# One completion wait of a token shift moved to its reader, and four low FP4 thresholds counted by two roundings to halves

### Which function is being tuned?

```python
def shift_tokens(t):                       # half of the channels come from the token before
    a, s = jnp.split(t, 2, -1)
    s = jnp.pad(s, ((0, 0), (1, 0), (0, 0)))[:, :-1]
    return jnp.concatenate([a, s], -1)

for i in range(6):                         # local layers, 16 heads of 64, windows of 32
    x = attn_layer(shift_tokens(x), Wqkv[i], q_scale[i], k_scale[i], Wo[i]) + x
    x = ffn_layer(shift_tokens(x), ln_g[i], ln_b[i], W1[i], b1[i], W2[i], b2[i]) + x

_GRID = jnp.array([0.0, 0.5, 1.0, 1.5, 2.0, 3.0, 4.0, 6.0])
_MID = jnp.array([0.25, 0.75, 1.25, 1.75, 2.5, 3.5, 5.0])

def fp4_quant_dequant(x):                  # blocks of 16 along the last axis
    xb = x.reshape(shape[:-1] + (shape[-1] // 16, 16))
    scale = jnp.maximum(jnp.max(jnp.abs(xb), axis=-1, keepdims=True) / 6.0, 1e-12)
    xn = xb / scale
    idx = jnp.searchsorted(_MID, jnp.abs(xn))
    return (_GRID[idx] * jnp.sign(xn) * scale).reshape(shape)

h = silu(fp4_linear(x, w_gate)) * fp4_linear(x, w_up)     # both factors of each product quantised
return fp4_linear(h, w_down)
```

### What does the change do?

In the local layers the three transfers of the last sequence's shift are issued as before, but SyncE no longer waits for them before it ends the attention block. The reader's own wait, in the feed-forward block, is unchanged.

In the FP4 quantisation the thresholds 0.25, 0.75, 1.25 and 1.75 are no longer counted one after the other. Adding and subtracting 1.5 * 2^22 rounds to a multiple of one half; a second rounding with an offset of 0.5 settles the ties the other way; the smaller of the two, capped at 2, is the value of the grid up to 2. Threshold 2.5 is added to it; 3.5 and 5.0 are counted as before. A buffer `odd` is new.

```diff
@@ shift_tokens
             sp.dma_start(dst[0:1, :, 64:128], src[P - 1:P, b, 0:4, 64:128]).then_inc(n, 16)
-            sp.wait_ge(n, so_far)
-            sp.sem_inc(S["passed"], 1)
+            if so_far is not None:
+                sp.wait_ge(n, so_far)
+                sp.sem_inc(S["passed"], 1)
@@ attention block, SyncE
                     def before_feed_forward(b):
                         sp.wait_ge(S["x_added"], count(b, 3) + 1)
-                        shift_tokens(sp, xsA[:, b], XA, b, "xa_loaded", shifted(b))
+                        shift_tokens(sp, xsA[:, b], XA, b, "xa_loaded", shifted(b) if b + 1 < B else None)
@@ fp4 (the three weight matrices)
+HALVES = 1.5 * 2 ** 22
+ODD_HALVES = HALVES + 0.5
     nc.vector.tensor_scalar(hi, ab, 5.0, 2.0, ALU.is_gt, ALU.mult)
-    step(nc.vector.tensor_scalar(lo, ab, 0.25, None, ALU.is_gt))
+    nc.vector.tensor_scalar(lo, ab, HALVES, HALVES, ALU.add, ALU.subtract)
+    step(nc.vector.tensor_scalar(odd, ab, ODD_HALVES, ODD_HALVES, ALU.add, ALU.subtract))
     nc.vector.scalar_tensor_tensor(out=hi, in0=ab, scalar=3.5, in1=hi, op0=ALU.is_gt, op1=ALU.add)
-    step(nc.vector.scalar_tensor_tensor(out=lo, in0=ab, scalar=0.75, in1=lo, op0=ALU.is_gt, op1=ALU.add))
-    nc.vector.scalar_tensor_tensor(out=hi, in0=ab, scalar=2.5, in1=hi, op0=ALU.is_gt, op1=ALU.add)
-    step(nc.vector.scalar_tensor_tensor(out=lo, in0=ab, scalar=1.25, in1=lo, op0=ALU.is_gt, op1=ALU.add))
-    step(nc.vector.scalar_tensor_tensor(out=lo, in0=ab, scalar=1.75, in1=lo, op0=ALU.is_gt, op1=ALU.add))
-    step(nc.vector.scalar_tensor_tensor(out=lo, in0=lo, scalar=0.5, in1=hi, op0=ALU.mult, op1=ALU.add))
+    step(nc.vector.scalar_tensor_tensor(out=lo, in0=lo, scalar=2.0, in1=odd, op0=ALU.min, op1=ALU.min))
+    step(nc.vector.scalar_tensor_tensor(out=lo, in0=ab, scalar=2.5, in1=lo, op0=ALU.is_gt, op1=ALU.add))
+    step(nc.vector.tensor_tensor(lo, lo, hi, ALU.add))
@@ last stage, VectorE, count(u)
                         nc.vector.tensor_scalar(hi, ab, 5.0, 2.0, ALU.is_gt, ALU.mult)
-                        step(nc.vector.tensor_scalar(lo, ab, 0.25, None, ALU.is_gt))
-                        for low, high in ((0.75, 3.5), (1.25, 2.5)):
-                            nc.vector.scalar_tensor_tensor(out=hi, in0=ab, scalar=high, in1=hi, op0=ALU.is_gt, op1=ALU.add)
-                            step(nc.vector.scalar_tensor_tensor(out=lo, in0=ab, scalar=low, in1=lo, op0=ALU.is_gt, op1=ALU.add))
-                        step(nc.vector.scalar_tensor_tensor(out=lo, in0=ab, scalar=1.75, in1=lo, op0=ALU.is_gt, op1=ALU.add))
+                        nc.vector.tensor_scalar(lo, ab, HALVES, HALVES, ALU.add, ALU.subtract)
+                        step(nc.vector.tensor_scalar(odd, ab, ODD_HALVES, ODD_HALVES, ALU.add, ALU.subtract))
+                        nc.vector.scalar_tensor_tensor(out=hi, in0=ab, scalar=3.5, in1=hi, op0=ALU.is_gt, op1=ALU.add)
+                        step(nc.vector.scalar_tensor_tensor(out=lo, in0=lo, scalar=2.0, in1=odd, op0=ALU.min, op1=ALU.min))
+                        step(nc.vector.scalar_tensor_tensor(out=lo, in0=ab, scalar=2.5, in1=lo, op0=ALU.is_gt, op1=ALU.add))
@@ last stage, VectorE, finish(u)
-                        step(nc.vector.scalar_tensor_tensor(out=lo, in0=lo, scalar=0.5, in1=part("one", u), op0=ALU.mult, op1=ALU.add))
+                        step(nc.vector.tensor_tensor(lo, lo, part("one", u), ALU.add))
```

More of the change, by code:

```diff
@@ L2415 @@
 DOWN = ((0, 128), (128, 128), (256, 96))
+HALVES = 1.5 * 2 ** 22
+ODD_HALVES = HALVES + 0.5
 def fp4(nc, v, step, src, out, t, signs_of, signs_ready):
     p, nb = src.shape[0], src.shape[1]
-    am, xn, ab, hi, lo = (t[k][0:p, 0:nb] for k in ("am", "xn", "ab", "hi", "lo"))
+    am, xn, ab, hi, lo, odd = (t[k][0:p, 0:nb] for k in ("am", "xn", "ab", "hi", "lo", "odd"))
     rc = t["rc"][0:p, 0:nb]
@@ L2471, in memory_and_fp4 @@
             raw = isb("raw", [P, 3, 32, QB]); wq = isb("wq", [P, 3, 32, QB])
-            t = {k: isb("t" + k, [P, 32, QB]) for k in ("xn", "ab", "hi", "lo", "sg")}
+            t = {k: isb("t" + k, [P, 32, QB]) for k in ("xn", "ab", "hi", "lo", "sg", "odd")}
             t.update({k: isb("t" + k, [P, 32]) for k in ("am", "rc")})
@@ L2747, in memory_and_fp4 @@
             tmp = {k: isb(k, [P, 2, 44, QB]) for k in ("xn", "ab", "sg", "ms")}
-            tmp.update({k: isb(k, [P, 1, 44, QB]) for k in ("one", "lo")})
+            tmp.update({k: isb(k, [P, 1, 44, QB]) for k in ("one", "lo", "odd")})
             tmp.update({k: isb(k, [P, 2, 44]) for k in ("am", "rc")})
@@ L2776, in memory_and_fp4 @@
             blocks_of = lambda u: 32 if u[0] == "x" else 44
-            part = lambda k, u: tmp[k][:, number[u] % 2 if k not in ("one", "lo") else 0, 0:blocks_of(u)]
+            part = lambda k, u: tmp[k][:, number[u] % 2 if k not in ("one", "lo", "odd") else 0, 0:blocks_of(u)]
             span = lambda k: slice(k * CH, (k + 1) * CH)
@@ L3062, in count @@
                     def count(u):
-                        hi, lo, ab = part("one", u), part("lo", u), part("ab", u)
+                        hi, odd, lo, ab = part("one", u), part("odd", u), part("lo", u), part("ab", u)
                         v.wait_ge(F["ab_ready"], number[u] + 1)
                         nc.vector.tensor_scalar(hi, ab, 5.0, 2.0, ALU.is_gt, ALU.mult)
-                        step(nc.vector.tensor_scalar(lo, ab, 0.25, None, ALU.is_gt))
-                        for low, high in ((0.75, 3.5), (1.25, 2.5)):
-                            nc.vector.scalar_tensor_tensor(out=hi, in0=ab, scalar=high, in1=hi, op0=ALU.is_gt, op1=ALU.add)
-                            step(nc.vector.scalar_tensor_tensor(out=lo, in0=ab, scalar=low, in1=lo, op0=ALU.is_gt, op1=ALU.add))
-                        step(nc.vector.scalar_tensor_tensor(out=lo, in0=ab, scalar=1.75, in1=lo, op0=ALU.is_gt, op1=ALU.add))
+                        nc.vector.tensor_scalar(lo, ab, HALVES, HALVES, ALU.add, ALU.subtract)
[3 more added lines that the diff above has]
+                        step(nc.vector.scalar_tensor_tensor(out=lo, in0=ab, scalar=2.5, in1=lo, op0=ALU.is_gt, op1=ALU.add))
                     def finish(u):
```

### Where does the old version spend its time?

One profiled execution on the slowest core, in us unless ns is written; L12 is line 12 of the kernel. 1 busy time (PEld: TensorE's weight loads), 2 busy tenths in 40 slices (PEclk: granted clock), 3 DMA queues, 4 the chain that ended last, 5 costly groups with the idle time before them and its releaser, 6 DMA issues. The chain is left out here.

```text
span 6056.3 us, 158309 instructions
## 1 busy us (share of the span) xinstructions
PE 4845.4 (80%) x66736; PEld 2886.7 (48%) x66736; DVE 4297.9 (71%) x6416; ACT 2312.6 (38%) x3178; POOL 3100.3 (51%) x1867
## 2 busy tenths in 40 slices
PE   4899689988998899889988998899846956852567
PEld 2556445544554455445544554455434644531345
DVE  4455389967996799679967997799742655525995
ACT  1344345534553455345534553455310422211232
POOL 4730067736773677357745774577433225773111
PEclk8899899999999999999999999999965977765665
DMA  3000000000000000000000000000034211233000
GB/s 113 1 4 2 24 13 9 9 23 13 9 9 23 12 10 9 23 12 10 9 23 10 11 9 23 10 12 9 24 116 184 53 50 54 86 77 57 1 1 15
DMA packets 225346, 175.62 MB, mean 29 GB/s; under 512 B 128012, under 2 KB 196638, under 8 KB 223006
## 3 DMA queue, kind: packets, MB, share of 16 engines
q1 hardware_dynamic: 198526, 127.81, 7.3%
q0 software_dynamic: 25856, 34.30, 2.2%
q10 hardware_dynamic: 288, 3.34, 0.1%
HBM read 103.01 MB, written 50.96 MB: 25 GB/s over the span
## 5 line engine op out<-in xcount | busy, mean ns | idle before, releaser
L1234 POOL TENSOR_TENSOR Lrn<-Lss,Lmhalf 128x16 f32<-128x16 f32 x384 | 1119.3, 2915 | 530.6 <-DVE Lss L1150 530.6
L990 PE MATMUL LpsT<-Luw,LxsT 128*32 128x512 f32 x6144 | 824.0, 607 | 57.6 <-issue 33.8
L1240 POOL TENSOR_TENSOR Lra<-Lra,Lrn 128x1024 f32<-128x1024 f32 x384 | 730.5, 1902 | 45.5 <-POOL Lrn L1234 30.4
L1081 ACT ACTIVATE LU<-LpsT 128x512 f32<-128x512 f32 x768 | 456.8, 595 | 539.8 <-PE LpsT L990 539.7
L1146 DVE TENSOR_REDUCE Lss<-Lsq 128x16 f32<-128x1024 f32 x384 | 466.5, 1215 | 153.1 <-ACT Lsq L1077 150.6
L1252 POOL TENSOR_TENSOR Lpr<-Lpr,Lrden 128x1024 f32<-128x1024 f32 x192 | 365.2, 1902 | 285.4 <-DVE Lrden L1212 285.4
L1168 DVE TENSOR_TENSOR Lra<-Lra,Lrb 128x1024 f32<-128x1024 f32 x384 | 468.9, 1221 | 6.6
L978 PE MATMUL LpsK<-Lwqk,LxsT 128*128 128x512 f32 x768 | 396.6, 640 | 45.9 <-ACT LkT L1098 32.8
L1011 PE MATMUL LpsU<-LkT,LqT 64*32 64x64 f32 x24576 | 425.2, 219 | 0.0
L978 PE MATMUL LpsQ<-Lwqk,LxsT 128*128 128x512 f32 x768 | 390.3, 632 | 37.3 <-ACT LqT L1086 15.5
L1011 PEld LDWEIGHTS LpsU<-LkT,LqT 64*32 64x32 f32 x24576 | 383.9, 109 | 63.2 <-issue 46.7
(11 more groups left out here) (589 smaller groups left out, 10069.8 us busy)
## 6 DMA issues: line engine op xcount, KB each, us to landing
Rtoep<-Kernels SPq DMA_DIRECT2D x32, 1024.0 KB
Lwqk<-L_ffn_Wqkv SPq DMA_DIRECT2D x7, 1024.0 KB, 5.0
Lxs<-XF SPq DMA_DIRECT2D x50, 128.0 KB
Lxs<-XF SPq DMA_DIRECT2D x50, 127.0 KB
LxsA<-LXA SPq DMA_DIRECT2D x48, 128.0 KB
LxsA<-LXA SPq DMA_DIRECT2D x48, 127.0 KB
BySlot<-L_ffn_c_empty SPq DMA_DIRECT2D x1, 5152.0 KB, 32.6
Cxb<-BySlot SPq DMA_DIRECT2D x16, 322.0 KB, 3.1
```

The lines of the kernel that those rows point to most:

```text
L990: m = nc.tensor.matmul(psT[32 * q:32 * q + 32, :], xsT[:, par, j, 32 * n:32 * n + 32], uw[:, q, :, :], start=True, stop=True, tile_positio ...
L1081: nc.scalar.activation(U[:, j, n, :], psT[:], ACT.Copy).then_inc(S["u_copied"], 1)
L1234: nc.gpsimd.tensor_tensor(rn[:, 16 * s:16 * s + 16], ss[:, 16 * s:16 * s + 16], mhalf[:, 16 * s:16 * s + 16], ALU.pow).then_inc(S["rn_read ...
L1240: nc.gpsimd.tensor_tensor(A, A, bcast(rn[:, 16 * s:16 * s + 16], 2, LD), ALU.mult).then_inc(S[nrm], 1)
```

### What were the times without the change?

| | |
|---|---|
| measured time, median of 3 | 6063.95 us (6062.76 to 6066.74) |
| the profiled execution's own time / span | 6058.17 us / 6056.3 us |
| busy share over the span: PE, DVE, ACT, POOL | 80%, 71%, 38%, 51% |
| mean granted TensorE clock | 0.876 of full speed |
| the six local layers | the third to the twenty-ninth slice of 40, roughly |
| last stage, recurrence and FP4 feed-forward | about 5640 to 5970 us |

### What was expected?

Block ends were taken as bound by SyncE's last shift, the last stage by VectorE (busy 305.34 of 330 us). Gains of 12.6 + 24 + 2.5 = 39 us gave 6025 us, range 6017 to 6038 us.

### What happened to the run time?

The edit saved 0.67% of the run time.

The changed kernel takes 6024.64 us (6021.53 to 6025.6, median of 4), the kernel before 6064.99 us in the same comparison. The ratio is 0.9933, with a 95% interval of 0.9916 to 0.995: 40 us, or 0.67%, faster.

What follows compares the result with a forecast made beforehand.

Steps and rivals of the forecast that it cites:

- The unit's price: Last stage's 24 units: two SCALAR_TENSOR_TENSOR fewer and one TENSOR_SCALAR more take 20.0 + 7.7 = 27.7 us off VectorE.
- the way to the other side: Last stage: add-and-subtract TENSOR_SCALAR takes twice 885 ns, 24 units lose about 25 us, kernel about 6076 us; slower: 0.01.
- How much of it shows: Last stage: about 24 of 27.7 us show, as shorter VectorE work meets waits on TensorE and ScalarE it just covered.
- The block's end: Six attention block ends: the last shift's completion wait goes, 2.1 us each, 12.6 us; the issues stay on the path.
- the meeting of the engines: End of each attention block: all engines wait until SyncE has passed the last shift; the meeting itself about 0.2 us.
- 2.22 us gap: Shift without a block end behind it: time from its last issue to the next, read as completion wait, about 2.2 us.
- 2.45 us gap: End of an attention block: time from the end of the third transfer's issue to VectorE's start.
- The weights: Quantisation of the three weight matrices: the same instruction difference gives about 2.5 us.

### Why was the prediction right, and where its terms were off?

**The main cause of the gain is that VectorE, which paces the 8 rounds of the last stage, executes two instructions with two tensor inputs less (885 ns each over 704 columns) and one with a single tensor input more (520 ns) in each of 24 units.** With the rounding in those rounds alone the kernel took 6037.35 us beside 6065.61 us before, 28.3 of the 40.4 us. In the trace VectorE's busy time in the rounds fell from 295.9 to 268.2 us and the rounds from 324.8 to 298.5 us.

- *The unit's price.* The prediction took 27.7 us off VectorE: 885 ns for an instruction with two tensor inputs over 704 columns, 521 ns for one with a single tensor input. The new instructions measured 884 and 520 ns, and 27.7 us is what left. Over 512 columns the added instruction took 527 ns and not the 420 that were estimated, but the group that lost half of its instructions there had averaged 738 ns and not 692, so the sum held. That the arithmetic of rounding could cost twice the 885 ns, the way to the other side, is refuted by the 520 ns; the loss put down for it, about 25 us, would by the prediction's own rows have been 27.7 us. The Trainium skill, page "VectorE: DVE Perf Modes", section "The perf-mode tier table", lists `tensor_scalar` on fp32 in SBUF at 2x and `tensor_tensor` at 1x; the trace agrees in the order and not quite in the ratio, with 520 and 892 ns for 704 columns, a factor of 1.7.
- *How much of it shows.* The prediction expected 24 of the 27.7 us, since a shorter VectorE would meet waits that it had covered. This was the step that gave too little: 26.3 us showed in the trace of the change, 26.9 us with the rounding in the rounds alone. The waits did appear, but small: the wait on TensorE ahead of one product of the read-out rose from 3.5 to 6.0 us in sum, the one on ScalarE stayed at 8.9 us, and all idle time in the rounds grew by 1.4 us. The limit did not pass to another engine: with one instruction with two tensor inputs added again per unit, 19.7 us of work in all, the rounds grew by 18.7 us and the kernel took 6043.15 us. TensorE's granted clock, which rose from 0.68 to 0.73 of full speed in the rounds, is not the cause: it stayed at 0.72 with that instruction added.
- *The block's end.* The prediction said that only the completion wait of the last shift goes and that the issues stay on the path. That held: VectorE's idle time at each of the six boundaries fell from 10.5 to 8.9 us, and with the same three transfers issued after the engines had met it fell to 0.4 us and the kernel to 5971.93 us. The size was off. The term was 6 x 2.1 = 12.6 us and the idle time measured 9.8 us less; with the wait taken away alone it was 9.9 us, and the medians gave 11.1 us (0.09 to 0.28%, or 5.5 to 17 us). The step that failed was to put the meeting of the engines at about 0.2 us by subtracting a 2.22 us gap elsewhere from the 2.45 us gap here: without the wait, 0.87 us still pass from the end of the last issue to VectorE's start. The 2.22 us gap was not all landing, either: SyncE's wait there takes 1.98 us in the mean (99.2 us in 50 waits), which leaves 0.24 us. The wait itself is 2.06 us in the mean, and behind it only 2.45 - 2.06 = 0.39 us passed. So about 0.5 us per boundary that ran beside the landing before is now in the open. What takes it is not settled; that the meeting alone takes 0.41 us when SyncE issues nothing ahead of it was measured. The Trainium skill, page "DMA: Bandwidth & Descriptors", section "Anatomy of one DMA — SWDGE (gpsimd) path", puts the fixed part of a transfer on GpSimd's path, from set-up to completion, at about 2.0 us. This wait for SyncE's transfers, 2.06 us, is of that size, but it is counted only from the end of the issue.
- *The weights.* The prediction gave 2.5 us to the three weight matrices quantised ahead of the rounds. In that stretch VectorE's busy time fell from 86.45 to 83.80 us, as priced, but the stretch only from 98.7 to 97.2 us. One matrix is quantised while TensorE still projects the tokens, and there VectorE's wait on TensorE rose from 4.5 to 6.1 us. VectorE is not the limit at that point, so most of what was saved there came back as waiting:

```profile
DVE MK L2673 <- PE Mps L2515: 4.5, 1, 4.5
```

```profile
DVE MK L2677 <- PE Mps L2519: 6.1, 1, 6.1
```

The first row is the wait before the change, the second after. No run had the weights changed alone, but six traces bear on them. From SyncE's first issue for the weights to the first quantised unit of the rounds, the three with the old weight code take 98.9 to 100.0 us, the three with the new one 98.2 to 98.5 us: 1.2 us less in the mean. The wait on TensorE is 4.5, 4.6 and 3.1 us in the former and 6.1, 5.5 and 5.7 us in the latter. So the term is real, and about half of what was priced.

Predicted were 12.6 + 24 + 2.5 = 39 us; the traces show 9.8 + 26.3 + 1.5 = 37.6 us and the medians 40.4 us. The forecast of 6025 us beside 6024.64 us is closer than its terms, and that closeness is luck: the boundary and the weights were put too high by 3.8 us, the rounds too low by 2.3 us. The medians of the two parts tried alone, 11.1 and 28.3 us, add to 39.4 us. The two profiled spans differ by 33.3 us only: the local layers end 6.7 us earlier and not 9.8, the levels between and the stretch of the weights give 1.9 us, the rounds 26.3 us, and behind the rounds the profiled execution of the changed kernel loses 1.6 us.

### What carries over to other kernels?

Here one engine was busy for nine tenths of a stage and went through a fixed order of work, and nearly all of the time taken off it showed (95%, in both directions); the price per instruction form could be read from a neighbouring row of the same shape. Replacing a form with two tensor inputs by one with a single input counts even if the number of instructions falls only by one.

At a block's end, ask for what the slowest stream still does, not only for what it waits for: the wait taken away was worth 1.6 us per boundary, the issues left in front of the meeting 8.5 us. Work whose result is needed late belongs behind the meeting.

### What did the runs show of the hardware beyond the expected?

- The third transfer of a shift moves one partition's 4 x 64 values and holds SyncE for 6.5 us, the first (128 partitions) for 0.65 and the second (127 partitions) for 0.69 us. It does so in every run, at a block's end and in the middle of one. The time is real: with the three transfers issued only after the engines had met, VectorE no longer waited for it, and SyncE's next issue began 0.23 us after it. Whether it belongs to this transfer or to what the one before it left in the queue wasn't tried. The Trainium skill, page "DMA: Bandwidth & Descriptors", section "Why a DMA increments its semaphore by 16 and not by 1", has a transfer with 127 partitions run on one transfer engine and one with 128 on 16; no run here shows whether that is behind the 6.5 us.
- The same code of the local layers, the one with the old wait, ended 6.6 us apart in two profiled executions (4424.6 and 4431.2 us), though three with the wait gone ended within 0.2 us (4417.7 to 4417.9 us). So a boundary term of 10 us can't be read well from a single pair of spans. The sum of the waits at the boundaries was the same to 0.1 us in every pair of runs with the same boundary code, and is the better measure.
